# Group sums of 110 of 192 weight units moved from TensorE's bf16 matmuls to a VectorE reduction and one fp32 matmul

## The chip, the cores and the metric

The kernel runs on 8 cores of one Trainium2 chip, as one program with the same weights on every core and 1024 tokens each. The time is device microseconds of the slowest core. A profiled execution gives the spans and the granted TensorE clock of each core, and the trace of the slowest. TensorE's clock has two levels here, 2.4 GHz (a granted clock of 1.00 in a stretch) and 1.2 GHz.

## The reference, cut to what matters

The program computes one transformer layer: an attention block with quantized linear layers and a feed-forward part of its own, and then a second feed-forward block on the layer-normed result. Only the second block is touched by the change. Its weights are made ternary in groups of 64 along the input dimension:

```python
def ternary_quant(w_fp32, g=64):
    w = w_fp32.astype(jnp.bfloat16)
    w_g = w.reshape(-1, g)
    scale = jnp.clip(jnp.mean(jnp.abs(w_g), axis=-1, keepdims=True), 1e-08, None)
    q = jnp.clip(jnp.round(w_g / scale), -1, 1)
    return (q * scale).reshape(w.shape)
wq_gu = ternary_quant(w_gate_up)           # [16384, 2048]
gu = jnp.einsum('bsd,hd->bsh', x, wq_gu)
gate, up = jnp.split(gu, 2, axis=-1)
h = silu(gate) * up
hn = rms_norm(h)
wq_p = ternary_quant(w_proj)               # [2048, 8192]
out = jnp.einsum('bsh,dh->bsd', hn, wq_p)
```

## The kernel before, in words

The span has stages: quantized q/k/v projections and attention (to about 1000 us), the first feed-forward part (to about 1575 us), gate/up of the second block (to about 2575 us) and its projection (to the end).

In the last two stages the weights come in NTU = 192 units of 128 x 2048 fp32, NGU = 128 for gate/up and NPR = 64 for the projection. A unit holds 16 k-tiles of 128 columns: `kc(ap)` views a unit as (partition, k, c). The input dimension is permuted on the host so that a group of 64 weights lies in four neighbouring partitions and in all 16 k-tiles of one column. The sum of a group's absolute values is therefore a sum over k and over four partitions.

One unit n goes through four engines:

- SyncE loads it into `stg[n % 2]`.
- ScalarE (`weight(n)`) writes its absolute values in bf16 to `wab[n % 2]` (L902, inc of `tw_abs`), once `tern` says that unit n-2 is quantized, and its signs to `wqg[n % 3]` (L905), once the matmuls of unit n-3 are done.
- TensorE (`group_sum(n)`, L588) makes the sums: 16 matmuls of 128 x 128 with the stationary matrix `quad` (1 where two partitions belong to one group of four), one for each k-tile, all added up in 128 columns of one PSUM bank. The result stands in every partition of a group.
- VectorE (`finish(n)`) waits for these sums, makes the scale `scl` from PSUM (L986), `half` = scl / 2 (L985), and in `quantize` three operations over 128 x 2048 bf16 (L989): abs > half, times scale, times sign. The last one increments `tern`.

TensorE's order in gate/up is written out by hand: wait for `tern` of unit u, `group_sum(u + 1)`, then `gu_matmuls(u, 0)` and `gu_matmuls(u, 1)` (L636), 16 matmuls of 512 columns each. In the projection it is the same with L691; every fourth unit (n % 4 == 3) has 8 fp32 transposes of 128 x 128 (L681) between `group_sum(n + 1)` and its matmuls.

VectorE's order in gate/up: `finish(n)` for each unit, and behind every odd n the two products of silu and up (`h2_of`) and the two additions of squares (`acc_of`), four operations of 512 columns. In the projection four such operations (`out_of`) stand behind every unit with n % 4 == 1.

Of the kernel before, what the change touches and what calls it, by code (L numbers as in the profile page):

```python
# [7 lines left out]
F32 = mybir.dt.float32  # L8
# [5 lines left out]
ALU = mybir.AluOpType  # L14
# [8 lines left out]
NGU, NPR = 128, 64  # L23
# [24 lines left out]
def build_program():  # L48
# [30 lines left out]
    def S(name):  # L79
        if name not in sems:  # L80
            sems[name] = st.enter_context(nc.semaphore(name))
        return sems[name]

    def V(off_b, rows, cols, dtype):
        o = int(off_b)
        sz = mybir.dt.size(dtype)
        assert o % sz == 0 and o + cols * sz <= int(ARENA_KB * KB), (o, cols, dtype)
        return arena[0:rows, o:o + cols * sz].bitcast(dtype)
# [12 lines left out]
    identb, identf, quad = V(1824, 128, 128, BF16), V(2080, 128, 128, F32), V(2592, 128, 128, BF16)  # L101
# [3 lines left out]
    def PV(off_kb, rows, cols, dtype):  # L105
        return V(9984 + int(off_kb * KB), rows, cols, dtype)
# [108 lines left out]
    def gs_bank(n):  # L215
        return pm[2 + n] if n < 2 else pm[5]
# [5 lines left out]
    wab = [PV(178 + 4 * i, 128, 2048, BF16) for i in range(2)]  # L222
    wqg = [PV(186 + 4 * i, 128, 2048, BF16) for i in range(3)]
    scl = [V(7936 + 256 * i, 128, 128, BF16) for i in range(2)]
    half = V(8448, 128, 128, BF16)
    ssacc = V(3840, 128, T, F32)
    silu_g = [PV(160 + i, 128, 512, BF16) for i in range(2)]
    xo1rd = [PV(16 + 4 * i, 128, T, F32) for i in range(2)]
    outsc = [PV(24 + 4 * i, 128, T, F32) for i in range(2)]
    rr3b = PV(32, 128, T, F32)  # L230
    NTU, NJ = NGU + NPR, 16

    def kc(ap):
        return ap.rearrange("p (k c) -> p k c", k=16)
# [145 lines left out]
    def tensor(e):  # L380
# [18 lines left out]
        for i in range(96):  # L399
# [7 lines left out]
            for k in range(KD):  # L407
                mm = e.matmul(pm[i % 4][:], actT[:, k, tc, :], wq2[w % 2][:, k * 512:(k + 1) * 512],  # L408
                              start=k == 0, stop=k == KD - 1)
# [92 lines left out]
        for i in range(32):  # L502
# [10 lines left out]
            for k in range(KD):  # L513
                mm = e.matmul(pm[obank[i % 4]][:], actT[:, k, tc, :], wo2[w][:, k * 512:(k + 1) * 512],  # L514
                              start=k == 0, stop=k == KD - 1)
# [67 lines left out]

        def group_sum(n):

            e.wait_ge(S("tw_abs"), n + 1)
            for k in range(KD):
                mm = e.matmul(gs_bank(n)[:, 0:128], quad, kc(wab[n % 2])[:, k, :], start=k == 0, stop=k == KD - 1)  # L588
            mm.then_inc(S("gs_mm"), 1)
# [9 lines left out]
        for w in range(1, 4):  # L599
            for g in range(2):  # L600
                for c in range(8):
                    e.wait_ge(S("dn_quant"), 8 * w + c + 1)
                    for ti in range(4):
                        tc = g * 4 + ti
                        if c == 0:
                            e.wait_ge(S("xo_add"), 8 * (w - 1) + tc + 1)
                        mm = dn_block(w, c, tc)
                    if g == 1 and c < 7:
                        mm.then_inc(S("dn_free"), 1)
                    if w == 3 and g == 1:  # L610
                        if c == 2:
                            e.wait_ge(S("xo_add"), 28)
                            z_turn(0)
                        elif c == 3:
                            group_sum(0)
                        elif c == 4:
                            z_turn(1)
                        elif c == 5:
                            z_turn(2)
                        elif c == 6:  # L620
                            group_sum(1)
                        elif c == 7:
                            z_turn(3)
# [19 lines left out]
        e.wait_ge(S("xo_add"), 32)  # L643
        z_turn(4)
        group_sum(2)
        e.wait_ge(S("tern"), 2)
        gu_matmuls(1, 0)
# [15 lines left out]
        for v in range(NPR):  # L663
            n = NGU + v
# [21 lines left out]
            for th in range(2):  # L686
# [3 lines left out]
                for kk in range(16):  # L690
                    mm = e.matmul(pm[o % 5][:], kc(wqg[n % 3])[:, kk, :], h2_t(q * 16 + kk)[:, th * 512:(th + 1) * 512],  # L691
                                  start=q == 0 and kk == 0, stop=q == 3 and kk == 15)
# [281 lines left out]
    def vector(e):  # L974
        C = Chain(e, S("v_step"))
# [7 lines left out]
        def ts(out, in0, s1, s2=None, op0=ALU.mult, op1=None):  # L983
            if op1 is None:
                return e.tensor_scalar(out=out, in0=in0, scalar1=s1, scalar2=s2, op0=op0)  # L985
            return e.tensor_scalar(out=out, in0=in0, scalar1=s1, scalar2=s2, op0=op0, op1=op1)  # L986

        def tt(out, a, b, op):
            return e.tensor_tensor(out=out, in0=a, in1=b, op=op)  # L989

        def red(out, in_, op, absval=False):
            return e.tensor_reduce(out=out, in_=in_, axis=AX.X, op=op, apply_absolute_value=absval)  # L992
# [371 lines left out]
        def over_k(ap):  # L1364
            return ap.unsqueeze(1).broadcast_to([128, 16, 128])

        def quantize(n, dst):

            w3 = kc(wab[n % 2])
            C.wait()  # L1370
            C(ts(half, scl[n % 2], 0.5))
            C.wait()
            C(tt(w3, w3, over_k(half), ALU.is_gt))
            C.wait()
            C(tt(w3, w3, over_k(scl[n % 2]), ALU.mult))
            C.wait()
            e.wait_ge(S("tw_sgn"), n + 1)
            tt(dst, wab[n % 2], dst, ALU.mult).then_inc(S("tern"), 1)

        def finish(n):  # L1380
            e.wait_ge(S("gs_mm"), n + 1)
            C(ts(scl[n % 2], gs_bank(n)[:, 0:128], 1.0 / 64.0, 1e-8, ALU.mult, ALU.max))
            quantize(n, wqg[n % 3])

        def h2_of(m):
            for th in range(2):
                e.wait_ge(S("gu_silu"), 2 * m + th + 1)
                e.wait_ge(S("gu_mm"), gpos(4 * m + 2 + th) + 1)
                tt(h2_t(m)[:, th * 512:(th + 1) * 512], silu_g[th], pm[(4 * m + 2 + th) % 5][:], ALU.mult).then_inc(
                    S("gu_h2"), 1)  # L1390
# [11 lines left out]
        def out_of(j):  # L1402
# [10 lines left out]
            for th in range(2):  # L1413
                a = outsc[b][:, th * 512:(th + 1) * 512]
                e.wait_ge(S("out_rd"), 2 * j + th + 1)
                tt(a, a, pm[6 + th][:], ALU.add).then_inc(S("out_ev"), 1)

        e.wait_ge(S("xo_add"), 24)
        for tc in range(NTC):
            C(red(l3c[tc][0], xo1_t(tc)[:, 0:1536], ALU.add))  # L1420
# [5 lines left out]
        norm_out(1)  # L1426
        z_keep(0)
        finish(0)
        norm_stats(2)
        z_keep(1)  # L1430
        norm_out(2)
        norm_stats(3)
        z_keep(2)
        norm_out(3)
        finish(1)
        z_keep(3)
        dn_add(3, range(4, 8))
        norm_stats(4)
        norm_out(4)
        finish(2)  # L1440
        for tc in range(5, 8):
            norm_stats(tc)
# [29 lines left out]
    block.tensor(tensor)  # L1472
    block.scalar(scalar)
    block.vector(vector)
    st.close()
    return nc
# [87 lines left out]
```

## Time and profile before

| | us |
|---|---|
| median of 3 runs | 3375.23 |
| lowest and highest run | 3095.08, 3526.86 |
| profiled execution, own time | 3097.34 |
| span of its slowest core | 3095.6 |
| spans of the other seven cores | 3083.9 to 3089.4 |
| granted clock, mean over the span, 8 cores | 0.974 to 0.977 |

The span is the time between the first and the last instruction of the slowest core; 1.7 us lie around it. All eight cores of the profiled execution are within 0.4% of each other. The median of the three runs stands 9.0% above the profiled execution, and the lowest run 0.1% under it. Every duration below is from the profiled execution.

### The profile page before, as it was taken

What the parts mean: (1) busy time and instruction counts of PE and PEld (TensorE: products, weight loads), DVE (VectorE), ACT (ScalarE), POOL (GpSimd) and SP (SyncE); (2) the same over time, 40 slices, a digit from 0 to 9 for tenths busy, and PEclk for the clock granted to TensorE, in tenths of its full rate; (3) what the DMA queues carried; (4) which work ended last, traced back from release to release, by engine and by line L of the source; (5) the groups of instructions that cost most, each with busy time, mean ns of one, the idle gap of its engine ahead of it and who ended that gap; (6) DMA issues with size and microseconds to landing.
All of it is one profiled execution on the core that took longest, in us unless ns stands there. A gap on an engine that the chain in (4) does not pass through costs nothing.

```text
span 3095.6 us, 43178 instructions; the slowest of 8 cores (3083.9 to 3095.6 us)
## 1 busy us (share of the span) xinstructions
PE 2778.7 (90%) x15814; PEld 1403.5 (45%) x15814; DVE 1714.5 (55%) x2382; ACT 1686.4 (54%) x1621; POOL 99.7 (3%) x174
## 2 busy tenths in 40 slices
PE   0149999669998999779989999999999999999999
PEld 0024444444443444334445555555555555555554
DVE  5757750576432111461556666666666666565555
ACT  5678886466412332454746666666666665444443
POOL 0000000000010000000000000000000000000000
PEclk9999999769999999889999999999999999999999
DMA  9977762028299884473533333333333334455452
GB/s 304 336 241 236 247 204 90 14 77 277 42 196 247 197 174 77 129 245 109 190 136 137 137 137 136 137 137 134 133 133 134 136 136 163 150 177 164 155 172 96
DMA packets 78175, 500.83 MB, mean 162 GB/s; under 512 B 9872, under 2 KB 11152, under 8 KB 23440
## 3 DMA queue, kind: packets, MB, share of 16 engines
q1 hardware_dynamic: 53488, 370.14, 35.0%
q0 software_dynamic: 24480, 127.94, 16.7%
q8 instruction: 129, 2.11, 0.3%
q14 instruction: 78, 0.64, 0.1%
HBM read 506.43 MB, written 25.17 MB: 172 GB/s over the span
## 4 chain that ended last, share of the span: by engine, by line
PE 84%; DMA 6%; DVE 5%; issue 3%; ACT 1%; SPq 0%; DVEq 0%; ACTq 0%; POOLq 0%
PE pm L636 28%; PE pm L691 14%; PE pm L527 13%; PE pm L408 11%; PE pm L588 6%; PE pm L567 5%; DMA arena<-wq_u 4%; PE pm L514 4%; DVE arena L989 2%; DMA arena<-wup_u 2%; DVE arena L992 1%; DMA arena<-x_hbm 1%; DVE arena L986 1%; PE pm L377 1%; PE pm L681 0%
## 5 line engine op out<-in xcount | busy, mean ns | idle before, releaser
L989 DVE TENSOR_TENSOR arena<-arena 128x2048 bf16<-128x2048 bf16 (+5 forms) x826 | 877.0, 1069 | 95.7 <-DVE arena L989 45.1
L636 PE MATMUL pm<-arena 128*128 128x512 bf16 x4096 | 909.2, 380 | 4.7 <-DVE arena L1361 2.1
L902 ACT ACTIVATE arena<-arena 128x2048 bf16<-128x2048 f32 x192 | 366.7, 1910 | 558.5 <-DVE arena L989 558.5
L636 PEld LDWEIGHTS pm<-arena 128*128 128x128 bf16 x4096 | 396.1, 98 | 461.1 <-issue 11.0
L527 PE MATMUL pm<-arena 128*128 128x512 bf16 x2048 | 447.1, 381 | 10.3 <-DMA arena<-wup_u 10.3
L691 PE MATMUL pm<-arena 128*128 128x512 bf16 x2048 | 452.5, 379 | 0.2 <-issue 0.2
L989 DVE TENSOR_TENSOR arena<-arena,pm 128x512 f32<-128x512 f32 (+1 forms) x350 | 221.6, 681 | 356.7 <-PE pm L527 352.0
L905 ACT ACTIVATE arena<-arena 128x2048 bf16<-128x2048 f32 x192 | 366.6, 1909 | 63.4 <-PE pm L636 37.2
L408 PE MATMUL pm<-arena 128*128 128x512 bf16 x1536 | 344.9, 381 | 10.1 <-DVE arena L986 10.1
L527 PEld LDWEIGHTS pm<-arena 128*128 128x128 bf16 x2048 | 201.0, 98 | 254.8 <-issue 17.0
L691 PEld LDWEIGHTS pm<-arena 128*128 128x128 bf16 x2048 | 198.4, 98 | 227.6 <-issue 0.9
L986 DVE TENSOR_SCALAR arena<-pm 128x128 bf16<-128x128 f32 (+1 forms) x195 | 56.5, 290 | 429.2 <-PE pm L588 423.4
L567 PE MATMUL pm<-arena 128*128 128x512 bf16 x1024 | 226.5, 383 | 27.7 <-DVE arena L1321 16.6
L986 DVE TENSOR_SCALAR arena<-arena 128x2048 bf16<-128x2048 bf16 (+4 forms) x202 | 148.4, 748 | 150.1 <-ACT arena L868 70.7
L408 PEld LDWEIGHTS pm<-arena 128*128 128x128 bf16 x1536 | 148.2, 98 | 177.8 <-issue 13.7
L848 ACT ACTIVATE arena<-pm 128x512 f32<-128x512 f32 x64 | 38.2, 597 | 327.9 <-PE pm L527 326.9
L588 PEld LDWEIGHTS pm<-arena 128*128 128x128 bf16 x3072 | 187.5, 98 | 45.3 <-issue 0.7
L588 PE MATMUL pm<-arena 128*128 128x128 bf16 x3072 | 202.9, 219 | 0.2 <-DVE arena L989 0.2
L707 ACT ACTIVATE arena<-arena 128x2048 bf16<-128x2048 f32 (+1 forms) x88 | 167.7, 1906 | 48.4 <-DMA arena<-wq_u 47.4
L377 PE MATMUL pm<-arena 128*128 128x128 bf16 x384 | 39.7, 249 | 158.3 <-DVE arena L985 158.3
L567 PEld LDWEIGHTS pm<-arena 128*128 128x128 bf16 x1024 | 100.6, 99 | 152.5 <-issue 36.1
L989 DVE TENSOR_TENSOR arena<-pm,arena 128x512 f32<-128x512 f32 x192 | 124.5, 685 | 75.3 <-PE pm L408 60.1
(118 smaller groups left out, 1698.9 us busy)
## 6 DMA issues: line engine op xcount, KB each, us to landing
arena<-wgu_u SPq DMA_DIRECT2D x128, 1024.0 KB, 4.8
arena<-wq_u SPq DMA_DIRECT2D x88, 1024.0 KB, 10.7
arena<-wpr_u SPq DMA_DIRECT2D x64, 1024.0 KB, 5.5
arena<-wdn_u SPq DMA_DIRECT2D x56, 1024.0 KB, 6.6
arena<-wup_u POOLq DMA_DIRECT2D x64, 512.0 KB, 6.8
arena<-x POOLq DMA_DIRECT2D x24, 1024.0 KB, 12.6
arena<-wo_u POOLq DMA_DIRECT2D x16, 1024.0 KB, 8.7
arena<-wo_u SPq DMA_DIRECT2D x16, 1024.0 KB, 7.0
```

The source lines that it names most:

```text
L408: mm = e.matmul(pm[i % 4][:], actT[:, k, tc, :], wq2[w % 2][:, k * 512:(k + 1) * 512], start=k == 0, stop=k == KD - 1)
L514: mm = e.matmul(pm[obank[i % 4]][:], actT[:, k, tc, :], wo2[w][:, k * 512:(k + 1) * 512], start=k == 0, stop=k == KD - 1)
L527: mm = e.matmul(pm[(j % 2) * 4 + g * 2 + th][:], upw[n % 4][:, k * 128:(k + 1) * 128], actT[:, k, th * 4:th * 4 + 4, :].rearrange("p t c - ...
L567: mm = e.matmul(pm[tc][:], svT[:, 31 - p, tc, :], wqd[c][:, kk * 512:(kk + 1) * 512], start=p == 0, stop=p == DN_K - 1)
L588: mm = e.matmul(gs_bank(n)[:, 0:128], quad, kc(wab[n % 2])[:, k, :], start=k == 0, stop=k == KD - 1)
L636: mm = e.matmul(pm[o % 5][:], kc(wqg[u % 3])[:, k, :], zT[th][:, k, :, :].rearrange("p t c -> p (t c)"), start=k == 0, stop=k == KD - 1)
L691: mm = e.matmul(pm[o % 5][:], kc(wqg[n % 3])[:, kk, :], h2_t(q * 16 + kk)[:, th * 512:(th + 1) * 512], start=q == 0 and kk == 0, stop=q == ...
L707: e.activation(out=sink, in_=src, func=AF.Abs, accum_out=msum[:, col:col + 1]).then_inc(S("mean_abs"), 1)
L902: e.activation(out=wab[n % 2], in_=stg[n % 2], func=AF.Abs).then_inc(S("tw_abs"), 1)
L905: e.activation(out=dst, in_=stg[n % 2], func=AF.Sign).then_inc(S("tw_sgn"), 1)
L986: return e.tensor_scalar(out=out, in0=in0, scalar1=s1, scalar2=s2, op0=op0, op1=op1)
L989: return e.tensor_tensor(out=out, in0=a, in1=b, op=op)
```

## The change

For the units in `ksum_units` VectorE itself adds the 16 k-tiles of the absolute values (one `tensor_reduce` over the view (partition, c, k), whose innermost step is 128 bf16 elements), in fp32 to `ksum`; TensorE then joins the four partitions with a single fp32 matmul of 128 columns, whose stationary matrix `quadf` is `quad` in fp32. The units are the odd ones from 5 to 127 in gate/up (62), and those with n % 4 != 2 in the projection (48), 110 of 192. The reduction for unit n + 1 is issued behind `quantize(n)`, so ahead of `h2_of` or whatever follows. The matmul waits for the semaphore `ksum`. For all 192 units `half` is now made from PSUM right behind `scl`, with no wait between the two.

```diff
+    quadf, ksum = V(8704, 128, 128, F32), V(9216, 128, 128, F32)
...
+    def k_summed(n):
+        return n % 2 == 1 if n < NGU else n % 4 != 2
+
+    ksum_units = [n for n in range(5, NTU) if k_summed(n)]
+    ksum_no = {n: i + 1 for i, n in enumerate(ksum_units)}
...
         def group_sum(n):
 
+            if n in ksum_no:
+                e.wait_ge(S("ksum"), ksum_no[n] + 1)
+                e.matmul(gs_bank(n)[:, 0:128], quadf, ksum, start=True, stop=True).then_inc(S("gs_mm"), 1)
+                return
             e.wait_ge(S("tw_abs"), n + 1)
             for k in range(KD):
                 mm = e.matmul(gs_bank(n)[:, 0:128], quad, kc(wab[n % 2])[:, k, :], start=k == 0, stop=k == KD - 1)
...
             w3 = kc(wab[n % 2])
             C.wait()
-            C(ts(half, scl[n % 2], 0.5))
-            C.wait()
             C(tt(w3, w3, over_k(half), ALU.is_gt))
...
         def finish(n):
             e.wait_ge(S("gs_mm"), n + 1)
             C(ts(scl[n % 2], gs_bank(n)[:, 0:128], 1.0 / 64.0, 1e-8, ALU.mult, ALU.max))
+            C(ts(half, gs_bank(n)[:, 0:128], 0.5 / 64.0, 0.5e-8, ALU.mult, ALU.max))
             quantize(n, wqg[n % 3])
+            if n + 1 in ksum_no:
+                e.wait_ge(S("tw_abs"), n + 2)
+                red(ksum, wab[(n + 1) % 2].rearrange("p (k c) -> p c k", k=16), ALU.add).then_inc(S("ksum"), 1)
...
+        e.tensor_copy(quadf, quad).then_inc(S("ksum"), 1)
         e.wait_ge(S("xo_add"), 24)
```

## Rows read from the trace of the kernel before

**Rows 1.** The page: busy time by engine, then the chain that ended last.
```profile
PE 2778.7 (90%) x15814; PEld 1403.5 (45%) x15814; DVE 1714.5 (55%) x2382; ACT 1686.4 (54%) x1621; POOL 99.7 (3%) x174
...
PE 84%; DMA 6%; DVE 5%; issue 3%; ACT 1%; SPq 0%; DVEq 0%; ACTq 0%; POOLq 0%
```
**Rows 2.** Windows in gate/up and the projection: busy by engine, granted clock, DMA.
```profile
1700.00:2300.00 600.00, 600.00 (x3695) 309.65 (x3694) 411.85 (x539) 368.50 (x307) 0.00 (x0) 1.00 0.38 136
2590.00:2900.00 310.00, 310.00 (x1936) 164.23 (x1934) 181.82 (x231) 152.32 (x83) 13.10 (x18) 1.00 0.49 161
```
**Rows 3.** The chain in order of time, 2000 to 2040 us: start, us, what.
```profile
2005.18 0.89 PE pm L588 x16
2006.07 6.91 PE pm L636 x32
2012.98 0.89 PE pm L588 x16
```
**Rows 4.** The chain in order of time, 2600 to 2640 us.
```profile
2632.55 0.89 PE pm L588 x16
2633.44 0.88 PE pm L681 x8
```
**Rows 5.** Who waited for whom, 1600 to 2500 us: total, times, longest.
```profile
ACT arena L902 <- DVE arena L989: 315.2, 114, 4.1
DVE arena L986 <- PE pm L588: 227.0, 115, 5.9
PE pm L636 <- DVE arena L989: 2.0, 1, 2.0
```
**Rows 6.** The timeline, 2002.9 to 2013.5 us: start, us, engine, what, [idle before].
```profile
2002.95 2.47 DVE L989 TENSOR_TENSOR arena<-arena,pm 128x512 bf16<-128x512 bf16 x4
2003.12 1.91 ACT L902 ACTIVATE arena<-arena 128x2048 bf16<-128x2048 f32 x1 [3.74 <-DVE arena L989]
...
2005.02 1.06 PE L588 MATMUL pm<-arena 128*128 128x128 bf16 x16
...
2005.91 7.07 PE L636 MATMUL pm<-arena 128*128 128x512 bf16 x32
2006.18 0.29 DVE L986 TENSOR_SCALAR arena<-pm 128x128 bf16<-128x128 f32 x1 [0.76 <-PE pm L588]
2006.58 0.19 DVE L985 TENSOR_SCALAR arena<-arena 128x128 bf16<-128x128 bf16 x1
2006.88 2.56 DVE L989 TENSOR_TENSOR arena<-arena 128x2048 bf16<-128x2048 bf16 x2
...
2009.61 1.23 DVE L989 TENSOR_TENSOR arena<-arena 128x2048 bf16<-128x2048 bf16 x1 [0.17 <-DVE arena L989]
```
**Rows 7.** VectorE's groups by form: busy us, mean ns, idle before.
```profile
L989 DVE TENSOR_TENSOR arena<-arena 128x2048 bf16<-128x2048 bf16 x578 | 708.1, 1225 | 78.2 <-DVE arena L989 34.4 <-ACT arena L905 2.7 <-DVE arena L985 1.0
...
L992 DVE TENSOR_REDUCE arena<-arena 128x1 f32<-128x2048 f32 x32 | 72.9, 2279 | 22.3 <-DMA arena<-mask 21.5
...
L989 DVE TENSOR_TENSOR arena<-arena 128x2048 f32<-128x2048 f32 x16 | 36.6, 2288 | 0.8
...
L992 DVE TENSOR_REDUCE arena<-arena 128x1 f32<-128x1536 f32 x8 | 13.4, 1743 | 0.0
```
**Rows 8.** The timeline, 2581 to 2585 us: a wait of TensorE on VectorE.
```profile
2581.45 1.23 DVE L989 TENSOR_TENSOR arena<-arena 128x2048 bf16<-128x2048 bf16 x1 [0.17 <-DVE arena L989]
...
2582.94 1.05 PE L588 MATMUL pm<-arena 128*128 128x128 bf16 x16 [0.24 <-DVE arena L989]
```
**Rows 9.** The timeline, 2590 to 2594.5 us: the fp32 matmuls of L672.
```profile
2591.63 1.94 PE L672 MATMUL pm<-arena 128*128 128x512 f32 x4
2592.11 0.19 PEld L672 LDWEIGHTS pm<-arena 128*128 128x128 f32 x1 [0.24 <-issue]
...
2593.40 1.46 PE L691 MATMUL pm<-arena 128*128 128x512 bf16 x6
```
**Rows 10.** The timeline, 2570 to 2588 us: VectorE at the change of stages.
```profile
2574.68 1.88 DVE L989 TENSOR_TENSOR arena<-arena,pm 128x512 bf16<-128x512 bf16 x3 [1.66 <-PE pm L636]
```
**Rows 11.** Fp32 matmuls of 512 columns (L561 and L672): count, duration min/median/max ns.
```profile
L561 PE MATMUL pm<-arena x4: 1061/1061/1190, 1291.2 to 1293.9; 128*128 128x512 f32 x4
...
L672 PE MATMUL pm<-arena x4: 592/592/648, 2591.6 to 2593.0; 128*128 128x512 f32 x4
```

## The prediction, made blind

> **What bounds the kernel now.** I read the page's busy times and chain first: TensorE is busy 90% of the span and is 84% of the chain [rows 1]. The change touches only the last two stages, so I then took windows inside them. In both TensorE is busy all of the time at a granted clock of 1.00; VectorE is busy 69% of gate/up and 59% of the projection [rows 2]. The chain there is TensorE alone, in a beat of 7.80 us for each unit: 0.89 us for the 16 matmuls of a group sum and 6.91 us for the 32 large ones [rows 3]; in every fourth unit of the projection 0.88 us of transposes are added [rows 4]. The table of waits confirms it: TensorE waited once for VectorE in 900 us of gate/up, while VectorE's first operation of a unit waited 115 times for the group sum, 227 us in all [rows 5]. So a group sum is on the path that sets the end, and VectorE has room on average. But the room is not where the change puts its work, and that needs the timeline.
>
> The timeline of one unit gives the clockwork [rows 6]. I call s the start of VectorE's first operation on unit n (2006.18). TensorE's large matmuls of unit n-1 had started at s - 0.27 (2005.91). They take 6.91, so the next group sum can start at s + 6.64, and the large matmuls of unit n start at s + 6.64 + 0.89 = s + 7.53. VectorE ends quantizing at s + 4.66 (2009.61 + 1.23 - 2006.18). It is ahead of TensorE by 2.0 us. That, and not the mean idle share, is the room for a reduction that stands between the end of the quantizing and the next group sum.
>
> **What is removed.** For 110 units 16 bf16 matmuls, 0.89 us each time, 98 us in all. What stands in their place: a reduction on VectorE (r, below), a handoff to TensorE, and one fp32 matmul (f).
>
> f: the trace has fp32 matmuls of 512 columns. Two of them appear as four records, start to the next stage's first matmul 2593.40 - 2591.63 = 1.77 us [rows 9]; so one pass over 512 columns, of which two matmuls make 8 if each takes four, is 0.22 us, about the 0.216 us that a bf16 matmul of 512 columns takes (6.91 / 32). For 128 columns four passes are 4 x 0.055 = 0.22 us, and with 0.05 of lead 0.27. From above it is bounded by the weight loads, 0.19 us each, two of them, and the last passes, 0.11: 0.49 [rows 9]. I take 0.35, between the two; the ends move the sum by -9 to +15 us.
>
> Handoff: where TensorE did wait for VectorE, its first matmul started 0.26 us after the operation's end (2582.94 against 2582.68) [rows 8]; its idle time is given as 0.24, which I take.
>
> `half` from PSUM: the second operation started 0.40 after the first because it waited for it; four independent operations of 0.68 us took 2.47, so they start 0.60 apart and overlap by 0.08 [rows 6]. Without the wait the pair of small ones ends 0.09 earlier, a PSUM operation of 0.29 in place of one of 0.19 included. For the 82 other units this shortens what TensorE hides anyway: nothing. By the same overlap the reduction, which depends on nothing just before it, starts 0.08 before the end of the last product. So ksum is complete at s + 4.66 - 0.09 - 0.08 + r = s + 4.49 + r, and its matmul starts at s + 4.73 + r, or at s + 6.64 if that is later. **The point where the change turns is r = 1.91**: beyond it each further nanosecond of the reduction is on the path.
>
> **The reduction, r.** The trace has reductions over 2048 contiguous fp32 values at 2.279 us and over 1536 at 1.743 [rows 7]: 1.047 ns for each element and 0.135 fixed. None has the change's pattern, an element of bf16, then a hop of 256 bytes, 2048 times. The lower end is the contiguous rate, 2.28. A gain below it would need two elements at a time, as bf16 products have it (1225 against 2288 ns for fp32, rows of contiguous operands [rows 7]); neighbours of this pattern aren't neighbours in memory, so I leave that out of the range and give it a small chance. The upper end is that each hop costs a second slot: 0.135 + 2 x 2.144 = 4.42. Halfway is 3.35. Here every element hops, not some of them, so I lean to the upper half and take r = 3.7, with both ends kept for the range.
>
> The Trainium skill, "Vector Engine (DVE) Microarchitecture Reference", section 5.2 "Measured stream behaviour on trn2", speaks against the change: a port keeps the full rate only when it gets runs of at least two adjacent words, and one source that hops every element costs 1.73 ns against 1.054. By that figure the reduction would be an estimated 75 + 2048 x 1.73 ns = 3.6 us, and the sum would be 3210 us instead of 3222. No row of this trace shows such a pattern. The same section also has a one-source stream between two regions that ran at the full rate, which would be 3074, the first rival.
>
> **The sum.** For a unit with the reduction whose predecessor has no transposes, the large matmuls start at s + 4.73 + r + f = s + r + 5.08 instead of s + 7.53: r - 2.45 more. There are 62 in gate/up and 32 in the projection (n % 4 of 3 and 0). For the 16 with n % 4 = 1 the transposes of the unit before cover more: the start was s + 7.52 + 0.89 = 8.41, and is now the later of s + 7.52 and s + 4.73 + r, plus 0.35. With r = 3.7 that is 94 x 1.25 = 117 us and 16 x (8.78 - 8.41 = 0.37) = 6 us.
>
> VectorE is not the bound of the pair even so: the odd unit begins at about s + 9.0, its quantizing takes 4.57 and the four operations behind it 2.47, to s + 16.1; the even unit's group sum, made by TensorE, ends at about s + 7.53 + 1.25 + 6.91 + 0.89 + 0.27 = s + 16.9. Behind TensorE's new wait stand the 32 matmuls of a unit, and no other engine's input but VectorE's own next sums. The wait for `tw_abs` on VectorE costs nothing: the absolute values of the next unit are written from 2003.12 to 2005.03, over 5 us before the reduction [rows 6]. ScalarE's next one starts on `tern`, which is incremented ahead of the reduction; no DMA is moved. Once, at the change of stages, the reduction for unit 129 goes in front of `h2_of(63)`, where VectorE waited 1.66 us for TensorE [rows 10]; about 2 us of 3.7 stick out. The copy of quadf, once and 0.3 us, lies in the stage before, hidden by its waits.
>
> Together 117 + 6 + 2 = 125 us, from the profiled execution's own 3097.3 to **3222 us**, a ratio of 1.040. This is on the scale of the profiled execution, beside which the lowest run stands (3095.08); the median of the three runs, 3375.23, is 9% above it, and I don't forecast on that scale. A difference of 2%, 62 us, is about what a measurement of this kernel can tell.
>
> **Rivals.**
>
> 1. *The hops are free*, r = 2.28. The ksum matmul starts at s + 7.01, 0.37 late, and still each of the 94 units gains 7.53 - 7.36 = 0.17, each of the 16 gains 8.41 - 7.87 = 0.54: -16 - 9 + 1 = -24, 3074 us. Nothing in the trace excludes it: every reduction of the trace, from SBUF or PSUM, runs at one element a slot. It ends on the other side, not slower. The point that decides between the two signs is r = 2.45, and slower by 2% begins at about r = 3.15.
> 2. *All hidden*: the reduction packs two elements, r about 1.2. The matmul starts without a wait, 110 x (0.89 - 0.35) = -59, 3038 us. Speaks against it: the pattern.
> 3. *More than two slots*, for instance three, because 256-byte hops meet again in the same part of the memory: r = 0.135 + 3 x 2.144 = 6.57, 94 x 4.12 + 16 x 3.24 = +439, 3536 us.
> 4. *The clock falls.* With my r TensorE waits 1.8 us in each pair of units. At the lower of its two levels a record of 512 fp32 columns takes 1061 ns in place of 592 [rows 11]. If a tenth of the 1500 us of matmuls ran at half rate, 150 us would come on top: 3370 us. Speaks against it: TensorE stays busy about 90% in that case.
>
> That the change doesn't do what it says could only be by f: with 0.49 it is still shorter than 0.89.
>
> **How the numbers follow.** The forecast (r from 3.1 to 4.42; 3155 to 3300 us) gets 0.55, the first rival 0.30, the second 0.03, the third 0.05, the fourth 0.05, and 0.02 is for an r between the first two cases. The range must then take in the forecast's own and the first rival: 3055 to 3310, which leaves out the rest, and the odd end of each. Faster by over 2% is the second rival, 0.03; within 2% are the first rival and the lower edge of the forecast, 0.33; slower is the rest, 0.64.
>
> **What would show it.** The reduction's mean duration decides: 3.7 us by the forecast, 2.28 by the first rival. TensorE's group of the fp32 matmul should show waits on VectorE's reduction of r - 1.91 each: 1.8 us by the forecast, 0.4 by the rival, about 110 times; VectorE's waits for the group sum should shrink; two records for each fp32 matmul, and about 0.35 us until the large ones. The beat of a pair in gate/up should be 16.85 us by the forecast and 15.43 by the rival, where it was 15.60. The prediction is wrong if r is outside 3.1 to 4.42, if the granted clock leaves 1.00 in these stages, or if the quantizing operations themselves grow longer.

## The result, and the profile after

| | before | after |
|---|---|---|
| median of 6 runs, us | 3096.12 | 3255.43 |
| lowest and highest run, us | 3093.1, 3526.86 | 3206.03, 3512.11 |
| span of the slowest core in the profiled execution, us | 3095.6 | 3204.7 |
| granted clock over the span, 8 cores | 0.974 to 0.977 | 0.973 to 0.975 |

The ratio of the changed kernel to the kernel before is **1.0357, 95% interval 1.0339 to 1.0375**: slower. Some executions of either kernel run with a lower clock on one die or both; the medians mix them in (that is how the 3375.23 of three runs came about), the ratio leaves them out.

The profiled span grew by 109.1 us. The large matmuls of gate/up run from 1556.3 to 2574.2 us before and from 1555.0 to 2641.5 after (starts of the first and the last), 68.6 us longer for 63 changed units: the 62 of gate/up, and unit 128, whose sum stands ahead of the large matmuls of unit 127. From there to the end it was 521.4 us and is 563.2, 41.8 longer for the other 47.

The first rows are the page of the kernel after, busy times and the chain; they answer to [rows 1].

```profile
PE 2734.2 (85%) x14274; PEld 1329.5 (41%) x14274; DVE 2110.4 (66%) x2493; ACT 1687.6 (53%) x1621; POOL 99.7 (3%) x174
...
PE 56%; DVE 28%; issue 8%; DMA 6%; ACT 1%; DVEq 1%; SPq 0%; ACTq 0%; POOLq 0%
DVE arena L1003 14%; PE pm L647 14%; PE pm L534 13%; DVE arena L1000 11%; PE pm L415 10%; PE pm L574 5%; PE pm L702 4%; DMA arena<-wq_u 4%; PE pm L521 3%; DVE arena L997 2%; PE pm L599 2%; DMA arena<-wup_u 2%; PE pm L595 2%; DMA arena<-x_hbm 1%; PE pm L384 1%
```

TensorE's busy time fell by 44.5 us and the kernel got slower: the chain now leaves TensorE (84% before, 56% after) and goes through VectorE for 28% of the span, half of it in the reduction, L1003. Windows of gate/up (1700 to 2300) and of the projection (2750 to 2950), with the columns of [rows 2]: TensorE is no longer busy all of the time, and in these two its granted clock is still 1.00.

```profile
1700.00:2300.00 600.00, 545.86 (x2953) 265.31 (x2951) 514.94 (x541) 346.50 (x288) 0.00 (x0) 1.00 0.36 127
2750.00:2950.00 200.00, 179.95 (x925) 86.94 (x922) 173.88 (x158) 89.71 (x47) 8.75 (x12) 1.00 0.45 154
```

Between the two windows, at the change of stages, it is not. The first two rows below are of the kernel after, the third of the kernel before over its change of stages.

```profile
2640.00:2650.00 10.00, 6.19 (x21) 2.42 (x20) 9.62 (x11) 3.39 (x4) 1.80 (x2) 0.83 0.37 107
2670.00:2680.00 10.00, 7.10 (x31) 3.48 (x30) 8.01 (x7) 7.62 (x5) 0.00 (x0) 0.86 0.41 138
2570.00:2610.00 40.00, 39.60 (x243) 20.60 (x241) 23.86 (x30) 23.05 (x19) 1.80 (x2) 1.00 0.46 156
```

TensorE on the timeline of the kernel after there: each of the two falls comes behind a wait that is twice as long as in the steady beat, and the 32 matmuls behind it take 8.75 and 8.59 us where they take 7.07 elsewhere, 3.2 us more together.

```profile
2644.87 0.46 PE L595 MATMUL pm<-arena 128*128 128x128 f32 x2 [2.97 <-DVE arena L1003]
2646.17 8.75 PE L702 MATMUL pm<-arena 128*128 128x512 bf16 x32 [0.84 <-DVE arena L1000]
...
2676.13 0.46 PE L595 MATMUL pm<-arena 128*128 128x128 f32 x2 [2.90 <-DVE arena L1003]
...
2677.46 8.59 PE L702 MATMUL pm<-arena 128*128 128x512 bf16 x32
```

All eight cores of this execution show both falls; no core of the kernel before shows one there.

VectorE's groups by form answer to [rows 7]: the same operations as before keep their durations, and the new reduction stands at 3670 ns beside the contiguous one of 2279.

```profile
L1000 DVE TENSOR_TENSOR arena<-arena 128x2048 bf16<-128x2048 bf16 x578 | 708.2, 1225 | 77.0 <-DVE arena L1000 33.6 <-ACT arena L916 2.8 <-DVE arena L997 0.5
L1003 DVE TENSOR_REDUCE arena<-arena 128x128 f32<-128x2048 bf16 x110 | 403.8, 3670 | 0.7 <-ACT arena L913 0.7
...
L1003 DVE TENSOR_REDUCE arena<-arena 128x1 f32<-128x2048 f32 x32 | 72.9, 2279 | 21.1 <-DMA arena<-mask 20.3
```

The waits in 1620 to 2640 us answer to [rows 5]; there TensorE had waited once. VectorE's waits for the group sum fell from 227.0 us in 900 to 95.6 in 1020.

```profile
PE pm L595 <- DVE arena L1003: 92.7, 62, 1.8
DVE arena L997 <- PE pm L599: 51.6, 60, 1.2
DVE arena L997 <- PE pm L595: 44.0, 61, 1.1
```

One pair of units on the timeline, 2040 to 2075 us, answers to [rows 6].

```profile
2051.03 7.07 PE L647 MATMUL pm<-arena 128*128 128x512 bf16 x32
2051.30 0.49 DVE L997 TENSOR_SCALAR arena<-pm 128x128 bf16<-128x128 f32 x2 [0.87 <-PE pm L599]
2051.89 2.56 DVE L1000 TENSOR_TENSOR arena<-arena 128x2048 bf16<-128x2048 bf16 x2
...
2054.62 1.23 DVE L1000 TENSOR_TENSOR arena<-arena 128x2048 bf16<-128x2048 bf16 x1 [0.17 <-DVE arena L1000]
2055.76 3.68 DVE L1003 TENSOR_REDUCE arena<-arena 128x128 f32<-128x2048 bf16 x1
...
2059.56 0.30 PEld L595 LDWEIGHTS pm<-arena 128*128 128x128 f32 x2 [1.95 <-issue]
2059.59 0.46 PE L595 MATMUL pm<-arena 128*128 128x128 f32 x2 [1.49 <-DVE arena L1003]
...
2059.89 7.07 PE L647 MATMUL pm<-arena 128*128 128x512 bf16 x32
2060.16 0.49 DVE L997 TENSOR_SCALAR arena<-pm 128x128 bf16<-128x128 f32 x2 [0.72 <-PE pm L595]
```

With s = 2051.30 the quantizing ends at s + 4.55 (2055.85), the reduction at s + 8.14 (2059.44), the fp32 matmul starts 0.15 later and the large ones 0.30 after it, at s + 8.59. Before it was s + 7.53: 1.06 us more. TensorE's idle time is the 1.49 in the bracket; the pair takes 16.66 us (2043.23 to 2059.89) in place of 15.60.

### The profile page after: what moved, and what is told of

Read it like the earlier page. It is cut to its first block, busy times and chain, and to the rows that moved or that the text cites. A ratio compares the mean times of both kernels' runs of the same rounds, so it can differ in the third digit from the quotient of the medians.

```text
span 3204.6 us, 40127 instructions; the slowest of 8 cores (3196.4 to 3204.7 us)
## 1 busy us (share of the span) xinstructions
PE 2734.2 (85%) x14274; PEld 1329.5 (41%) x14274; DVE 2110.4 (66%) x2493; ACT 1687.6 (53%) x1621; POOL 99.7 (3%) x174
## 4 chain that ended last, share of the span: by engine, by line
PE 56%; DVE 28%; issue 8%; DMA 6%; ACT 1%; DVEq 1%; SPq 0%; ACTq 0%; POOLq 0%
DVE arena L1003 14%; PE pm L647 14%; PE pm L534 13%; DVE arena L1000 11%; PE pm L415 10%; PE pm L574 5%; PE pm L702 4%; DMA arena<-wq_u 4%; PE pm L521 3%; DVE arena L997 2%; PE pm L599 2%; DMA arena<-wup_u 2%; PE pm L595 2%; DMA arena<-x_hbm 1%; PE pm L384 1%
## 5 line engine op out<-in xcount | busy, mean ns | idle before, releaser
L1000 DVE TENSOR_TENSOR arena<-arena 128x2048 bf16<-128x2048 bf16 (+5 forms) x826 | 877.7, 1070 | 94.8 <-DVE arena L1000 44.5
L647 PEld LDWEIGHTS pm<-arena 128*128 128x128 bf16 x4096 | 398.9, 98 | 466.2 <-issue 15.6
L1003 DVE TENSOR_REDUCE arena<-arena 128x128 f32<-128x2048 bf16 (+2 forms) x153 | 490.6, 3210 | 41.6 <-DMA arena<-mask 20.8
L534 PEld LDWEIGHTS pm<-arena 128*128 128x128 bf16 x2048 | 200.4, 98 | 253.8 <-issue 14.7
L702 PEld LDWEIGHTS pm<-arena 128*128 128x128 bf16 x2048 | 200.4, 98 | 231.3 <-issue 6.0
L415 PEld LDWEIGHTS pm<-arena 128*128 128x128 bf16 x1536 | 148.1, 98 | 177.8 <-issue 13.5
L997 DVE TENSOR_SCALAR arena<-pm 128x128 bf16<-128x128 f32 (+1 forms) x387 | 94.3, 285 | 170.8 <-PE pm L595 83.3
L595 PE MATMUL pm<-arena 128*128 128x128 f32 x220 | 50.4, 311 | 151.9 <-DVE arena L1003 151.9
L384 PE MATMUL pm<-arena 128*128 128x128 bf16 x384 | 39.7, 249 | 158.2 <-DVE arena L996 158.2
L574 PEld LDWEIGHTS pm<-arena 128*128 128x128 bf16 x1024 | 101.1, 99 | 152.2 <-issue 36.8
```

What stands on the lines that cost most here:

```text
L534: mm = e.matmul(pm[(j % 2) * 4 + g * 2 + th][:], upw[n % 4][:, k * 128:(k + 1) * 128], actT[:, k, th * 4:th * 4 + 4, :].rearrange("p t c - ...
L574: mm = e.matmul(pm[tc][:], svT[:, 31 - p, tc, :], wqd[c][:, kk * 512:(kk + 1) * 512], start=p == 0, stop=p == DN_K - 1)
L595: e.matmul(gs_bank(n)[:, 0:128], quadf, ksum, start=True, stop=True).then_inc(S("gs_mm"), 1)
L647: mm = e.matmul(pm[o % 5][:], kc(wqg[u % 3])[:, k, :], zT[th][:, k, :, :].rearrange("p t c -> p (t c)"), start=k == 0, stop=k == KD - 1)
```

## The experiments

The short edits are against the changed kernel. The ratios are to the kernel before.

**e1_contig.** The reduction over the same number of values, contiguous.

```diff
-                red(ksum, wab[(n + 1) % 2].rearrange("p (k c) -> p c k", k=16), ALU.add)
+                red(ksum, wab[(n + 1) % 2].rearrange("p (c k) -> p c k", k=16), ALU.add)
```

> The changed kernel with the reduction's view of the absolute values contiguous (16 neighbours for each result instead of 16 values 256 bytes apart); the sums are then not those of the groups, everything else is as changed. Theory: the 1.39 us that the hops add (3.67 against 2.28 us) are the loss. With the handoff of 0.15 and the 0.30 of the fp32 matmul seen in the trace after, a unit changes by r - 2.61 = -0.33 us, 94 times, and by -0.59 16 times: -31 - 9 + about 4 once = -36 us, a ratio of 0.988. Rival: the wait itself costs (a restart of TensorE behind it, or a lower clock), whatever the reduction's length down to 2.02 us: then TensorE still waits in 94 units and the kernel stays slower than before, at 1.02 or more.

Measured: **0.9889 (0.9825 to 0.9953)**. One view turned the sign. The reduction's group and the chain (start, us, what) of this kernel:

```profile
L1003 DVE TENSOR_REDUCE arena<-arena 128x128 f32<-128x2048 bf16 x110 | 250.7, 2279 | 0.7 <-ACT arena L913 0.7
```

```profile
2044.86 6.91 PE pm L647 x32
2051.76 0.09 issue
2051.86 0.46 PE pm L595 x2
2052.32 6.91 PE pm L647 x32
2059.22 0.89 PE pm L599 x16
2060.11 6.91 PE pm L647 x32
```

The pair is 15.25 us (2044.86 to 2060.11) and TensorE is the chain again, with 0.09 us where 1.5 were. The fp32 matmul and the handoff are still there, so they are not the loss; the 1.39 us that the hops add to each reduction are. The two falls of the clock are gone with them: in this kernel the granted clock is 1.00 all through the change of stages (2540 to 2640 us).

**e2_half_k.** The hop stays, half of the hops go.

```diff
-                red(ksum, wab[(n + 1) % 2].rearrange("p (k c) -> p c k", k=16), ALU.add)
+                red(ksum, wab[(n + 1) % 2][:, 0:1024].rearrange("p (k c) -> p c k", k=8), ALU.add)
```

> The changed kernel with the strided reduction over 8 of the 16 k-tiles only; half of each group's sum is left out in the 110 units. The hop stays, the number of hops is halved. Theory: the price is linear in the hops, r = 0.135 + 1024 x 1.726 ns = 1.90 us, under the 2.02 at which TensorE no longer waits: 110 x -0.59 = -65 us, about -61 with what is lost once, a ratio of 0.980, and no waits on the reduction in the trace. Rival: a strided view costs something fixed per instruction (about 1.4 us): r would be 2.6 and the kernel within 0.5% of before.

Measured: **0.9795 (0.9732 to 0.9858)**. The group's mean, and TensorE's waits for the reduction in 1620 to 2560 us:

```profile
L1003 DVE TENSOR_REDUCE arena<-arena 128x128 f32<-128x1024 bf16 x110 | 212.7, 1934 | 0.7 <-ACT arena L913 0.7
...
PE pm L595 <- DVE arena L1003: 2.4, 2, 1.2
```

1.93 us where 1.90 was expected from a price per hop and 2.6 from a fixed one. At this length the wait is gone but for two at the change of stages, and the whole of the expected gain appears. The turning point lies between this 1.93 us and e1_contig's 2.28, where a short wait is back; the clockwork put it at 1.91, and at 2.02 with the terms of the trace after.

**e3_no_ksum.** Nothing of the change but `half` from PSUM.

```diff
-    ksum_units = [n for n in range(5, NTU) if k_summed(n)]
+    ksum_units = [n for n in range(5, NTU) if False]
```

> The changed kernel with no unit in the reduction's list: all 192 group sums by 16 bf16 matmuls, and only half taken from PSUM and the copy of quadf stay. Theory: TensorE hides it, ratio 1.000 within 0.003; finish is 4.55 instead of 4.66 us. Rival: a second operation on the PSUM bank that TensorE writes next disturbs, 0.1 us for each of 192 units, a ratio of 1.006.

Measured: **0.9981 (0.9944 to 1.0018)**: no change that can be measured. Within that interval this part of the change costs nothing and gives nothing by itself.

**e4_probe.** The step of the reduction, alone on the engine, in a kernel that does nothing else; none of the layer is computed. One of its forms, the view of the change (L74; `three` issues each three times):

```python
        for a, b in three(of, xb[:, 0:2048].rearrange("p (k c) -> p c k", k=16)):
            e.tensor_reduce(out=a, in_=b, axis=AX.X, op=ALU.add).then_inc(step, 1)
```

> None of the layer is computed: VectorE alone runs reductions of 2048 values to 128 sums of 16, in bf16 with steps of 1, 2, 4, 8, 16, 32, 128 and 130 elements and in fp32 with steps of 1, 2, 4 and 128, three of each one after the other, and then sums of two halves of 1024 bf16 values with bf16 and fp32 results. Theory: the price depends on whether the next value lies in the same small piece of memory; it is 2.28 us for the smallest steps, rises somewhere between 4 and 32 bytes, and is flat at 3.67 beyond, with 130 like 128. Rival one: steps of a power of two meet in one part of the memory, so 130 is at 2.28 and 16 or 32 differ from 128. Rival two: any step over 1 costs the whole. The bf16 sum of 1024 is to take 0.69 us by half the slope of the products, with an fp32 result 1.2.

Measured, by group (busy us, mean ns of one). By source line the forms are: bf16 with steps of 1, 2 and 4 elements (2, 4, 8 bytes) L62, L64, L66; of 8, 16, 32, 128 and 130 L68, L70, L72, L74, L76; fp32 with steps of 1 and 2 (4, 8 bytes) L78, L80; of 4 and 128 L82, L84; the sums of halves L86 and L88.

```profile
L70 DVE TENSOR_REDUCE arena<-arena 128x128 f32<-128x2048 bf16 x3 | 11.4, 3809 | 0.3
L76 DVE TENSOR_REDUCE arena<-arena 128x128 f32<-128x2048 bf16 x3 | 11.4, 3784 | 0.3
L68 DVE TENSOR_REDUCE arena<-arena 128x128 f32<-128x2048 bf16 x3 | 11.2, 3736 | 0.3
L82 DVE TENSOR_REDUCE arena<-arena 128x128 f32<-128x2048 f32 x3 | 11.2, 3736 | 0.3
L84 DVE TENSOR_REDUCE arena<-arena 128x128 f32<-128x2048 f32 x3 | 10.7, 3578 | 0.3
L74 DVE TENSOR_REDUCE arena<-arena 128x128 f32<-128x2048 bf16 x3 | 10.7, 3573 | 0.3
L72 DVE TENSOR_REDUCE arena<-arena 128x128 f32<-128x2048 bf16 x3 | 10.7, 3567 | 0.3
...
L80 DVE TENSOR_REDUCE arena<-arena 128x128 f32<-128x2048 f32 x3 | 6.9, 2286 | 0.3
L66 DVE TENSOR_REDUCE arena<-arena 128x128 f32<-128x2048 bf16 x3 | 6.9, 2285 | 0.3
L88 DVE TENSOR_TENSOR arena<-arena 128x1024 f32<-128x1024 bf16 x3 | 3.7, 1225 | 0.3
L86 DVE TENSOR_TENSOR arena<-arena 128x1024 bf16<-128x1024 bf16 x3 | 2.1, 692 | 0.3
```

It is a step and not a slope. Steps of up to 8 bytes cost nothing (2285 to 2286 ns), steps of 16 bytes and more cost 3567 to 3809; nothing between 8 and 16 was tried. It goes by bytes: fp32 with 4 elements and bf16 with 8 give the same 3736. Step 130 is no better than 128 (3784 against 3573), so the power of two is not to blame. In the layer the same reduction took 3670, 97 more than alone; where these come from is open.

**e5_gateup** and **e6_proj.** The change in one stage only; the comments name the run.

```diff
-    ksum_units = [n for n in range(5, NTU) if k_summed(n)]
+    ksum_units = [n for n in range(5, NGU) if k_summed(n)]      # e5_gateup
+    ksum_units = [n for n in range(NGU, NTU) if k_summed(n)]    # e6_proj
```

> The change in gate/up alone (62 units). Theory, with the constants of the trace after: each unit's large matmuls start 3.67 - 2.61 = 1.06 us later, 66 us, a ratio of 1.021. Rival: VectorE's load over a pair (two quantizings, one reduction, four operations) is the bound rather than the single unit's latency; then gate/up, where the load of a pair is highest, should carry nearly all of the 111 us, 1.03 or more.

> The change in the projection alone (48 units). Theory: 32 units at 1.06 and 16 behind transposes at 3.67 - 3.49 = 0.18 us, 34 + 3 = 37 us and about 4 once, a ratio of 1.013. Rival (VectorE's load over four units is the bound): the projection has room, 4 x 4.55 + 3 x 3.67 + 2.5 = 31.7 us against 32.1 of TensorE's beat before, so it should cost nothing, 1.000.

Measured: **1.0224 (1.0199 to 1.0249)** and **1.0133 (1.0116 to 1.0151)**. Together they make the 3.6% of the whole. The rival, VectorE's load over several units, would have put nearly everything into gate/up and nothing into the projection. What counts is the latency of each single unit from group sum to group sum.

**e7_fold4** and **e8_fold2.** The same idea, in a form that fits. VectorE adds halves of the unit, contiguous and with bf16 results, into free memory; TensorE does the remaining k-tiles in bf16.

```diff
+    def fold_ok(n):
+        return 5 <= n < 110 or n >= NGU + 3
+
+    def fbuf(n):
+        return PV(0 if n < NGU else 40, 128, 1024, BF16), PV(4 if n < NGU else 44, 128, 512, BF16)
+
+    fold_units = [n for n in range(5, NTU) if fold_ok(n)]
+    ksum_units = fold_units
...
-                e.matmul(gs_bank(n)[:, 0:128], quadf, ksum, start=True, stop=True).then_inc(S("gs_mm"), 1)
+                for k in range(4):
+                    mm = e.matmul(gs_bank(n)[:, 0:128], quad, fbuf(n)[1][:, k * 128:(k + 1) * 128], start=k == 0, stop=k == 3)
+                mm.then_inc(S("gs_mm"), 1)
...
-                red(ksum, wab[(n + 1) % 2].rearrange("p (k c) -> p c k", k=16), ALU.add).then_inc(S("ksum"), 1)
+                w, (fa, fb) = wab[(n + 1) % 2], fbuf(n + 1)
+                C(tt(fa, w[:, 0:1024], w[:, 1024:2048], ALU.add))
+                C.wait()
+                tt(fb, fa[:, 0:512], fa[:, 512:1024], ALU.add).then_inc(S("ksum"), 1)
```

e8_fold2 has only the first addition, and eight matmuls over `fa`.

> Instead of the reduction VectorE adds halves: 1024 + 1024 contiguous bf16 values, then 512 + 512, and TensorE sums the remaining four k-tiles with four bf16 matmuls; in 166 units (5 to 109, and 131 to 191), with sums rounded to bf16 twice. Theory (what stands between quantizing and group sum must end within 2.02 us): 0.69 + 0.11 + 0.43 = 1.23 us, hidden; each unit saves 12 of 16 matmuls, 0.67 us: 111 us, less about 0.2 us in each pair of gate/up where VectorE's load comes up to the beat, so about 100, a ratio of 0.968. Rival: any work added behind the quantizing in every unit makes VectorE the bound in gate/up, since the unit behind the four extra operations starts 1 us late: the gain is under half of that, 0.985.

> The same with only the first of the two additions and eight matmuls, in the same 166 units. Theory: 0.69 us, hidden, 8 of 16 matmuls saved: 166 x 0.45 = 74 us, a ratio of 0.976, linear with the matmuls saved. Rival (VectorE is the bound in the four-tile version): this one is as fast as that or faster.

Measured: **0.9662 (0.9643 to 0.9681)** and **0.9760 (0.9741 to 0.9779)**. Both are faster than either kernel, and the gain goes with the matmuls saved: about 104 us for 12 and 74 us for 8 in each of 166 units, 0.052 and 0.056 for each matmul. The rival, VectorE as the bound, wanted the second to be at least as fast as the first. The chain of e7_fold4, 2040 to 2075 us:

```profile
2042.21 6.91 PE pm L656 x32
2049.12 0.22 PE pm L603 x4
2049.34 6.91 PE pm L656 x32
2056.25 0.26 PE pm L603 x4
2056.51 6.91 PE pm L656 x32
```

TensorE is all of it; the pair is 14.30 us where it was 15.60. On this kernel's timeline the product and both additions are three operations in 2.36 us:

```profile
2045.64 2.36 DVE L1009 TENSOR_TENSOR arena<-arena 128x2048 bf16<-128x2048 bf16 x3 [0.17 <-DVE arena L1009]
...
2047.92 2.48 DVE L1009 TENSOR_TENSOR arena<-arena,pm 128x512 bf16<-128x512 bf16 x4
...
2048.95 0.39 PE L603 MATMUL pm<-arena 128*128 128x128 bf16 x4
```

They end at 2048.00, 0.95 us before the group sum starts at 2048.95. The 0.2 us for each pair that I had expected to lose to VectorE's load came out as about 0.04 (0.26 against 0.22 before the even unit).

## Why the prediction was right or wrong

**The number and its scale: wrong as it stands.** 3222 us was made on the profiled execution's 3097.3, as a ratio of 1.040; the median of before that was shown was 3375.23. Against that median the line of the prediction reads as a kernel faster by 4.5%, the opposite of what its text and its chances say, and the change measured slower. The step that failed is the base of the sum, "from the profiled execution's own 3097.3", with "I don't forecast on that scale" beside it: it left the reader with a number and a median that can't be put side by side. Three more runs of before showed which of the two was typical: the median of all six is 3096.12, beside the profiled execution. The measured median of after, 3255.43, lies in the range, as does the lowest run of 3206.03. A forecast whose median and profiled execution are 9% apart should have been led by the ratio, or given on both scales.

As a ratio, 1.040 was forecast and 1.0357 measured, 125 us and 109. The mechanism held; three terms of the sum were mis-sized, and their errors partly cancel: the 94 units 17 us too dear, the 16 behind transposes 3 too dear, the change of stages over 4 too cheap.

**The bound and the room: right.** TensorE's beat of 7.80 us and VectorE's lead of 2.0 us described the kernel. e2_half_k shows the turning point from the one side (1.93 us, no wait in the beat, the whole gain) and e1_contig from the other (2.28 us, 0.09 us on the chain).

**The reduction, r = 3.7: right in size, measured 3.67.** The ends from the rows were far apart (2.28 and 4.42), and the choice between them was a lean, not a reading: that it came within 0.03 us is in part luck. The estimate of 3.6 us from the Trainium skill ("Vector Engine (DVE) Microarchitecture Reference", section 5.2) came within 0.07; the probe alone gives 3.57. That section's condition for the full rate, runs of two adjacent words, does not hold for this operation: the fp32 reduction with a step of two elements (8 bytes), which reads no two adjacent words, ran at 2286 ns, the contiguous rate. The first rival, free hops, fell by e4_probe in all forms of 16 bytes and more, and holds up to 8 bytes.

**The terms of each unit: too dear.** The handoff was taken as 0.24 and was 0.15; the fp32 matmul as 0.35 and was 0.30, near its lower bound of 0.27; the end of the quantizing with the overlap came at s + 4.47 in place of s + 4.49. So a unit costs r - 2.61 and not r - 2.45: 1.06 us at r = 3.67. For the 94 units that is 100 us where 117 were forecast, and e5_gateup's 2.24% and the 68.6 us by which gate/up grew (63 x 1.06 = 67) agree. The 16 units with n % 4 = 1 cost 16 x (3.67 - 3.49) = 3 in place of 6.

**The change of stages: too cheap.** What is left of the measured 109 is between 6 and 7 us, where 2 were forecast. The group sums place it. From unit 128's to unit 133's it was 42.38 us (2566.61 to 2608.99) and is 51.36 (2634.53 to 2685.89), 9.0 more, of which units 129, 131, 132 and 133 at their steady prices make 2.5. Half of the other 6.5 is the clock, the 3.2 us shown above. The rest lies in longer waits for VectorE: 2.97 and 0.84 us at unit 129, where the reduction stands in front of `h2_of(63)`, whose results the matmuls of unit 128 need, and 2.90 at unit 132 in place of 1.49. The prediction had the first of these in mind when it let 2 us stick out; the clock it had at nothing here.

**What was costed at nothing.** `half` from PSUM and the copy of quadf cost nothing that can be measured (e3_no_ksum), and VectorE waited 0.7 us in all for ScalarE's absolute values.

**The rivals.** The fourth, a falling clock at 150 us, fell: in the steady beat of both stages the clock stayed at 1.00 although TensorE waited 1.5 us in each pair. But one of the prediction's own signs of being wrong was a clock that leaves 1.00 in these stages, and at their change it did, for 3.2 us. The second (two elements at a time) and the third (three slots) fell with the 3670 ns.

## What to carry to other kernels

An engine that is busy two thirds of a stage has room on average, and what it can take off the bound is decided by its lead at the one place where the other waits: here 2.0 us, and 3.67 us of help cost 1.06 us each time. Before giving VectorE a reduction, look at the innermost step in bytes, since up to 8 bytes it ran at the contiguous rate and from 16 on it took 1.6 times as long; adding contiguous halves in bf16 (0.69 us for 1024 + 1024) did the better part of the same sum inside the lead. And where the median shown and the profiled execution are far apart, a forecast is a ratio first.

## What the runs showed of the hardware

- A reduction on VectorE of 2048 values with a step of 16 to 512 bytes takes 3567 to 3809 ns, with up to 8 bytes 2286 ns, in bf16 and fp32 alike. The small order among the larger steps (3736 at 16 bytes, 3809 at 32, 3567 at 64, 3573 at 256, 3784 at 260, 3578 in fp32 at 512) I can't explain. The Trainium skill, "SBUF — State Buffer", section "Door 1: The DMA port swizzle", speaks of lines of 16 bytes, of which each wants two accesses for the full rate; the probe agrees in that 8-byte steps are free and 16-byte steps are not. It also gives 4 fp32 or 8 bf16 elements as the distance that is free; that is a step of 16 bytes, and for this operation the measurement, 3736 ns, says otherwise.
- One fp32 matmul of 128 columns, fed by a wait, held TensorE for 0.30 us until the next bf16 matmul started, against 0.89 for sixteen bf16 ones, and VectorE could read its result 0.57 us after its start (2059.59 to 2060.16).
- Idle gaps of 1.5 us in each 16.7 left the granted clock at 1.00. Behind single waits of 2.97 and 2.90 us it was 0.83 and 0.86 over 10 us, and 32 matmuls took 8.75 and 8.59 us in place of 7.07. The length of the wait alone does not decide it: in e6_proj the first of the two falls came as well (0.83 in 2570 to 2580 us), but behind the same wait of 2.90 us (2599.41) the matmuls took 7.07 and the clock was 1.00. What does was not tried.
